# Running the experts by token parts, with the routing inside the first layer's last batches

### Which function is being tuned?

```python
x = x + jnp.tanh(g_xattn[0]) * _L0_xattn_ref(_layernorm(x), ctx, ctx, ...)   # 16 heads of 8
x = x + jnp.tanh(g_ffn[0])   * _L0_ffn_ref(_layernorm(x), ...)               # experts, below
x = x + jnp.tanh(g_xattn[1]) * _L1_xattn_ref(_layernorm(x), ctx, ...)        # 16 heads of 64, one k and v
x = x + jnp.tanh(g_ffn[1])   * _L1_ffn_ref(_layernorm(x), ...)

def _L0_ffn_ref(x, gate_w, gate_b, w1, b1, w2, b2):
    scores = softmax(x @ gate_w + gate_b)              # 8 experts
    topk_s, topk_i = jax.lax.top_k(scores, 2)
    wf = (one_hot(topk_i) * topk_s).sum(1)             # weight of each expert, 0 where not chosen
    for i in range(n_exp):                             # the last chosen expert wins
        wi = wf[:, i:i + 1]
        h = relu(xf * wi @ w1[i] + b1[i])              # 128 -> 512
        y = h @ w2[i] + b2[i]                          # 512 -> 128
        out = where(wi > 0, y, out)
```

### Which lines change?

The tokens form two parts: near (tiles 0 to 2) and far (tile 3). There are 16 rounds instead of eight: the eight experts over the near part, then the eight experts over the far part.

- The output projection of tiles 0 to 2 goes into batch 6, blocks 5 to 7; their residual and statistics into block 9; their normalisation, logits, routing and the weighing for the first two rounds into batch 7. The far part's projection, normalisation, logits and routing go between near rounds 0 to 5.
- ACT weighs the tokens, one instruction a tile; before, DVE weighed all tiles in one.
- Of the context statistics (13 pieces a batch), one batch is in the last attention batch instead of two, and seven between the near rounds instead of six.
- The first context's projection goes between rounds 7 to 9, its key transposes behind the first queries. Near tokens are normalised for the second layer during far round 9, and the far ones after the last round.
- Two loads on the SP queue change places.

```diff
-OUT_AT = ((8, 10, 14), (18, 20))
+OUT_AT = (18, 20)
-STATS_BY_EXPERT = (22, 10, 6, 10, 10, 10, 10)
+STATS_BY_ROUND = (8, 15, 15, 11, 9, 10, 14, 9)
+PARTS = (slice(0, 3), slice(3, 4))
+NEAR_OUT_AT, NEAR_X_AT, NEAR_READ_AT = (5, 6, 7), 9, 13
+NEAR_Z_AT, NEAR_LOGITS_AT, NEAR_BEST_AT, NEAR_WEIGHED_AT = (0, 2, 3), (4, 5, 7), 8, (18, 21, 23)
+FIRST_STATS_AT = 11
+FAR_OUT, FAR_Z, FAR_LOGITS, DISPATCH, BIAS = 0, 2, 3, 4, 5
+CONTEXT0_IN, T0_BANKS = (7, 8, 9), (5, 4, 5)
+ROUNDS = 2 * NE
...
-            copy_khi(0)
             fetch_stats(6)
             fetch_stats(7)
+            fetch_raw(2)
             late_weights()
+            copy_khi(0)
...
+            def attended(part):
+
+                ts = PARTS[part]
+                v.wait_ge(E["tanh_ready"], 1)
+                v.wait_ge(E["wo0_done"], part + 1)
+                src = (bank[6][0:RT, 0:3 * 128], bank[7][0:RT, 0:128])[part].rearrange("p (i d) -> p i d", d=128)
+                link(nc.vector.tensor_tensor(moe[:, ts], src, bo_bc[0:RT, None, :].broadcast_to([RT, ts.stop - ts.start, 128]), ALU.add))
+                link(nc.vector.scalar_tensor_tensor(x[:, ts], moe[:, ts], tgates[0:RT, 0:1], x[:, ts], ALU.mult, ALU.add))
+                statistics(x, ts, 1.0, EPS)
...
                     if L.n == 0 and isinstance(s, int) and s == B - 1:
-                        parts = [(b, k) for b in range(2) for k in range(NT + 1)]
-                        for b, k in parts[p * len(parts) // NH2:(p + 1) * len(parts) // NH2]:
-                            stats1(b, k)
+                        logits, best, second, winner = routing(0)
+                        if p == NEAR_Z_AT[0]:
+                            normalised(x, z, 1, PARTS[0])
+                        elif p == NEAR_LOGITS_AT[1]:
+                            logits()
+                        elif p == NEAR_BEST_AT:
+                            best()
+                            second()
+                            winner()
+                        if p >= FIRST_STATS_AT:
+                            stats1(0, p - FIRST_STATS_AT)
+                    if L.n == 0 and s == B - 2:
+                        if p == NEAR_OUT_AT[0] - 2:
+                            output_weights()
+                        elif p == NEAR_X_AT:
+                            attended(0)
...
-            weigh(0)
-            weigh(1)
-            parts = iter([(b, k) for b in range(2, B) for k in range(NT + 1)])
-            for e in range(NE):
-                if e + 2 < NE:
-                    weigh(e + 2)
-                if e < NE - 1:
-                    for _ in range(STATS_BY_EXPERT[e]):
+            attended(1)
+            logits, best, second, winner = routing(1)
+            parts = iter([(b, k) for b in range(1, B) for k in range(NT + 1)])
+            for r in range(ROUNDS):
+                part, e = divmod(r, NE)
+                if r < NE:
+                    for _ in range(STATS_BY_ROUND[r]):
-
-                if e < NE - 1:
-                    add_expert(e)
+                if r == FAR_LOGITS:
+                    logits()
+                elif r == FAR_LOGITS + 1:
+                    best()
+                elif r == FAR_LOGITS + 2:
+                    second()
+                    winner()
+                if e == NE - 1:
+                    tokens_added(part)
+                else:
+                    add_expert(r)
+                if r == FAR_OUT:
+                    normalised(x, z, 2, PARTS[1])
+                if e == BIAS + 1:
+                    add_bias(part)
+                if r in CONTEXT0_IN:
+                    item(A1, L1, "C", r - CONTEXT0_IN[0], 7, 0, 0)
+                if r - 1 in CONTEXT0_IN:
+                    low_half(0, r - 1 - CONTEXT0_IN[0])
+                if r == NE + 1:
+                    v.wait_ge(E["xw_ready"], NE)
+                    normalised(x, z, 3, PARTS[0])
+
+            for c in range(NCH):
+                item(A1, L1, "C", c, C1_SECOND[c], 1, 1)
+            v.wait_ge(E["xw_ready"], ROUNDS)
+            normalised(x, z, 4, PARTS[1])
...
+            def weigh(r):
+
+                ts, e = PARTS[r // NE], r % NE
+                a.wait_ge(E["weights_ready"], r // NE + 1)
+                need(a, E["xw_tr"], r - 1)
+                for i in range(ts.start, ts.stop):
+                    last = nc.scalar.activation(xw[:, r % 2, i, :], z[:, i, :], ACT.Identity, scale=sm[:, 6, i, e:e + 1])
+                done(last, "xw_ready")
+
+            def weighed(r):
+
+                a.wait_ge(E["xw_tr"], r + 1)
+                if r >= 2:
+                    a.wait_ge(E["up_done"], FC * (r - 2) + FC)
+                src = expert_columns(r)
+                done(nc.scalar.copy(src, bank[r % 2][:, 0:src.shape[1]]), "xwT_ready")
...
+                    if L.n == 0 and s == B - 2 and k == 2:
+                        a.wait_ge(moe_in, counts["moe_in"])
+                        done(nc.scalar.activation(tgates[:], gates[:], ACT.Tanh), "tanh_ready")
+                    if L.n == 0 and s == B - 1:
+                        if k == NEAR_Z_AT[2]:
+                            tokens(1, 0, bank[7][:, 0:3 * RT])
+                        elif k == NEAR_LOGITS_AT[2]:
+                            gate_exp(0)
+                        elif k == NEAR_WEIGHED_AT[0]:
+                            weigh(0)
+                        elif k == NEAR_WEIGHED_AT[0] + 1:
+                            weigh(1)
+                        elif k == NEAR_WEIGHED_AT[2]:
+                            weighed(0)
...
-                        a.wait_ge(E["expert_out"], e - 1)
-                    a.wait_ge(E["up_done"], FC * e + c + 1)
-                    done(nc.scalar.activation(hT[:, e % 2, c, :], bank[2 + c][:, 0:TOK], ACT.Relu,
+                    if c == 0 and r >= 2:
+                        a.wait_ge(E["expert_out"], r - 1)
+                    a.wait_ge(E["up_done"], FC * r + c + 1)
+                    done(nc.scalar.activation(hT[:, r % 2, c, ts.start * RT:ts.stop * RT], bank[2 + c][:, 0:n], ACT.Relu,
                                               bias=b1[:, e, c:c + 1]), "hidden_ready")
-                if e + 1 < NE:
-                    weighed(e + 1)
-                if e == 3:
-                    a.wait_ge(E["disp_tr"], 1)
-                    done(nc.scalar.copy(dispT, bank[7][0:NE, 0:TOK]), "dispT_ready")
-            for c in range(NCH):
-                item(A1, L1, "C", c, C1_SECOND[c], 1, 1)
-            a.wait_ge(E["tok_tr"], 3)
-            done(nc.scalar.activation(zT[:], bank[2][:, 0:TOK], ACT.Identity, bias=lng[:, 1:2], scale=lng[:, 0:1]), "zT_ready")
+                if r + 1 < ROUNDS:
+                    weighed(r + 1)
+                if r == FAR_Z:
+                    tokens(2, 1, bank[7][:, 0:RT])
+                elif r == FAR_LOGITS + 1:
+                    gate_exp(1)
+                if r + 2 < ROUNDS:
+                    weigh(r + 2)
+                if e == DISPATCH:
+                    a.wait_ge(E["disp_tr"], r // NE + 1)
+                    done(nc.scalar.copy(dispT[:, ts.start * RT:ts.stop * RT], bank[7][0:NE, 0:n]), "dispT_ready")
+                if r - 1 in CONTEXT0_IN:
+                    item(A1, L1, "C", r - 1 - CONTEXT0_IN[0], 7, 0, 0)
+            tokens(3, 0, bank[4][:, 0:3 * RT], True)
             for half in range(2):
                 a.wait_ge(E["q1_first"], half + 1)
                 done(nc.scalar.copy(QS[:, 0, half * HALF:half * HALF + HALF], bank[2 + half][:, 0:HALF]), "q1_first_hi")
+            for c in range(NCH):
...
+                    if L.n == 0 and s == B - 2:
+                        if p in NEAR_OUT_AT:
+                            output(NEAR_OUT_AT.index(p))
+                        elif p == NEAR_READ_AT - 1:
+                            pe.wait_ge(E["var_ready"], 2)
+                    if L.n == 0 and s == B - 1:
+                        if p == NEAR_Z_AT[1]:
+                            tokens(1, 0, bank[7])
+                        elif p == NEAR_LOGITS_AT[0]:
+                            logits(0)
+                        elif p == NEAR_WEIGHED_AT[1]:
+                            weighed(0)
...
+                dst = bank[6][0:RT, i * 128:i * 128 + 128] if i < NTT - 1 else bank[7][0:RT, 0:128]
-                pe.wait_ge(A0["normed"], 2 * i + 2)
+                pe.wait_ge(A0["normed"], 2 * i + 2 if i == NTT - 1 else B - 2)
+                nc.tensor.matmul(dst, bvb, woT[:], start=(i in (0, NTT - 1)), stop=False, skip_group_check=True)
                 for j in range(4):
-                    last = nc.tensor.matmul(bank[0][0:RT, i * 128:i * 128 + 128], O2[:, j, i * RT:i * RT + RT], wo0[:, j, :],
+                    last = nc.tensor.matmul(dst, O2[:, j, i * RT:i * RT + RT], wo0[:, j, :],
                                             start=False, stop=(j == 3), skip_group_check=True)
-                if i == NTT - 1:
+                if i >= NTT - 2:
...
-            pe.wait_ge(E["kv_copied"], 2)
```

(172 more changed lines are left out.)

183 lines of the change are left out of this document (75 added, 108 removed).

### What does the profiler show before the change?

The page is one execution under the profiler, slowest core; times in us unless marked ns, Lnnn a source line. Parts: engine busy times, 40 slices in busy tenths (PEclk is TensorE's granted clock), DMA queues, the critical chain, the costliest instruction groups (busy, mean ns, idle before and its releaser), DMA issues.

```text
span 615.7 us, 11796 instructions
## 1 busy us (share of the span) xinstructions
PE 539.5 (88%) x4378; PEld 311.6 (51%) x4378; DVE 449.3 (73%) x1000; ACT 313.1 (51%) x638; POOL 208.0 (34%) x232
## 2 busy tenths in 40 slices
PE   4779899999998957999797999999999999999452
PEld 2336467677666843877753335353535353335331
DVE  5877878877872775555776788888888888634766
ACT  3445676777777623443154464555554555543032
POOL 1400000000000422433201746767676667782100
PEclk9789999999999966999998999999999999999975
DMA  5341423754668234027120001010100000000000
GB/s 142 87 119 35 125 57 77 195 126 114 177 169 194 95 104 100 3 61 158 51 64 0 1 14 51 13 52 14 51 13 2 14 0 14 2 1 1 0 0 16
DMA packets 40480, 38.62 MB, mean 63 GB/s; under 512 B 16768, under 2 KB 32488, under 8 KB 40424
## 3 DMA queue, kind: packets, MB, share of 16 engines
q1 hardware_dynamic: 40424, 37.87, 23.6%
HBM read 26.42 MB, written 0.23 MB: 43 GB/s over the span
## 4 chain that ended last, share of the span: by engine, by line
PE 74%; DVE 16%; ACT 4%; issue 4%; POOL 1%; DMA 1%; SPq 0%; DVEq 0%; ACTq 0%; POOLq 0%
PE bank L1426 12%; PE bank L1359 10%; DVE mxc L716 6%; PE bank L1396 6%; PE bank L1414 6%; PE bank L1348 6%; PE bank L1398 5%; PE bank L1391 5%; PE bank L1565 5%; PE bank L1583 4%; PE bank L1341 4%; PE bank L1627 2%; PE bank L1663 2%; ACT P L1179 2%; PE bank L1321 1%
## 5 line engine op out<-in xcount | busy, mean ns | idle before, releaser
L716 DVE TENSOR_REDUCE mxc<-bank 128x1 f32<-128x500 f32 x336 | 213.5, 667 | 69.6 <-PE bank L1359 66.9
L1179 ACT ACTIVATE P<-bank 125x448 f32<-125x448 f32 x240 | 122.5, 546 | 60.8 <-PE bank L1398 38.3
L394 POOL TENSOR_TENSOR partial<-w,partial 125x448 f32<-125x448 f32 x72 | 84.4, 1196 | 11.1 <-ACT w L1179 8.4
L612 POOL TENSOR_TENSOR MB<-mx,mmask 128x224 bf16<-128x224 f32 x16 | 9.5, 596 | 213.4 <-DVE mx L722 182.2
L1396 PE MATMUL bank<-QS,KS 128*128 128x448 bf16 x192 | 69.1, 360 | 0.9 <-ACT QB L1160 0.9
L1391 PE MATMUL bank<-QS,KS 128*128 128x224 bf16 x384 | 66.1, 264 | 3.2 <-ACT P L1179 1.4
L1398 PE MATMUL bank<-QB,KS 128*128 128x448 bf16 x192 | 68.3, 356 | 0.0
L1359 PE MATMUL bank<-KS,QS 128*128 128x500 bf16 x168 | 62.4, 378 | 4.9 <-DVE mxc L716 4.7
L1179 ACT ACTIVATE w<-bank 125x448 f32<-125x448 f32 x96 | 49.5, 545 | 33.3 <-PE bank L1398 29.7
L394 POOL TENSOR_TENSOR partial<-P,partial 125x448 f32<-125x448 f32 x40 | 49.5, 1246 | 6.1 <-ACT P L1179 5.2
L1391 PEld LDWEIGHTS bank<-QS,KS 128*128 128x128 bf16 x384 | 32.6, 99 | 27.6 <-ACT P L1179 8.8
(11 more groups left out here) (211 smaller groups left out, 897.7 us busy)
## 6 DMA issues: line engine op xcount, KB each, us to landing
xT<-in_ctxT SPq DMA_DIRECT2D x16, 750.0 KB, 4.4
KS<-halves SPq DMA_DIRECT2D x48, 93.8 KB, 2.7
KS<-partial SPq DMA_DIRECT2D x32, 93.8 KB, 2.2
ctxN<-in_ctx SPq DMA_DIRECT2D x4, 750.0 KB
QS<-in_ctx SPq DMA_DIRECT2D x4, 750.0 KB
w<-in_L_ffn_w SPq DMA_DIRECT2D x2, 1024.0 KB
KS<-O SPq DMA_DIRECT2D x16, 93.8 KB, 2.2
KS<-KS SPq DMA_DIRECT2D x8, 187.5 KB, 2.5
```

Of the source, the lines that this page charges most:

```text
L394: unit.tensor_tensor(SP[:, half, :], a, other, ALU.add).then_inc(A[f"sum{half}"], 1)
L716: nc.vector.tensor_reduce(mxc[:, rt * NCH + j:rt * NCH + j + 1], bank[(c + par) % 2][:, 0:CH], AX.X, ALU.max)\
L1179: nc.scalar.activation(probabilities(L, k), score_bank[k % RING_S][0:KT, 0:HALF], ACT.Exp, scale=scale)\
```

### How long did it take before?

| what | before |
|---|---|
| median of 3 runs | 619.46 us (617.55 to 621.81) |
| the profiled execution's own time | 617.54 us |
| its span | 615.7 us |
| PE busy in the span | 539.5 us (88%) |
| DVE busy | 449.3 us (73%) |
| ACT busy | 313.1 us (51%) |
| POOL busy | 208.0 us (34%) |
| share of the chain of waits: PE, DVE, ACT, issue | 74%, 16%, 4%, 4% |

### Faster or slower?

Change in run time: +2.0%.

The changed kernel takes 631.54 us (median of 4 runs, 630.87 to 632.55) against 619.45 us before; the ratio is 1.0195 with a 95% interval of 1.0165 to 1.0224. It is about 12 us slower. The forecast was 606.5 us, faster.

A forecast was written before the change was run, and what follows sets the result against it. The prediction took TensorE to wait on latency at the seam between the layers and to be full after it. Gains of 24 us less losses of 11 us made 13 us, so 606.5 us, likely 599 to 614.

The forecast's parts named there:

- one more batch of statistics in a shorter stretch: 2.5 us: Expert rounds: DVE, busy 25.7 of 45.0 us, also takes the last tile's routing and these statistics; estimated loss 2.5 us.
- Gained: 21.7 us of gap: Seam between the layers: TensorE's wait from last value product to first expert product goes, 21.7 us gained.
- 3 us of half clock: First expert after the gap: it ran at half clock, 5.94 us against 3.01 us later; about 3 us gained.
- 2.5 us for ACT's extra work: Last attention batch: ACT, busy 12.4 of 15.0 us, gets some 3 us of weighing and copies; estimated loss 2.5 us.
- At 2.5 us, eight far rounds: Far expert rounds: each takes 2.5 us for 1.7 us of products because of handovers; eight lose an estimated 6 us.
- I estimate 4 us gained: Last down product to queries, 8.5 us before: three tiles are normalised during the far rounds; 4 us gained.
- 3.2 us for the projection: Between expert rounds: the first context's projection, formerly hidden by the gap, now costs 3.2 us.
- 1.5 us for transposes: First context's transposes, formerly hidden by the gap, now cost an estimated 1.5 us.
- The forecast's rival, far rounds at 4.2 us each: Far rounds: every handover exposed, 14 us more, about 620 us; no own chance, within 1% got 0.14.

### Why was the prediction wrong?

**The main cause of the 12 us.** The change took context 1's statistics out of the last attention batch, put context 0's behind the routing there, and left seven instead of six contexts for the near rounds. A load of a context needs its buffer's last statistics done, so contexts 2 and 3 were asked for at 216.65 and 234.1 us instead of at 205.4 and 208.9 us, and contexts 4 to 7 after them. DVE then waited for them (9.5 us for contexts 4 to 7, 1.5 us for context 3) with the expert sums queued behind, PE waited for DVE, and the near rounds took 63.4 us. With the loads of contexts 4 to 7 left out and DVE's work unchanged the kernel took 621.2 us instead of 631.5 us; with the statistics of contexts 0 and 1 put at the start of the last batch, and all loads present, 620.4 us (below: with the early statistics). The first leaves 1.8 us over the kernel before, the second 1.0 us.

**The step that failed.** The prediction priced the moved statistics as work of DVE ("one more batch of statistics in a shorter stretch: 2.5 us"). It read DVE's busy time, 25.7 of 45.0 us, and not what the statistics release. Their price was the later start of the loads: 11.1 us. The kernel before already had a sign of it: the statistics waited 2.4 us for a load there, so the loads had no slack to give. This step alone does not account for the miss: with it undone the kernel is even with the one before and not 13 us faster. Three more terms were off, as the sum below shows.

**The clock.** Part of the price came through PE's clock. Right behind a wait of 4.5 us at 250 to 254.5 us, in a stretch of mean granted clock 0.72 (252 to 264 us), the same up product took 4.51 us instead of 2.26 us, at 1.2 instead of 2.4 GHz. The Trainium skill, "TensorE: Matmul & The Clock Gate", section "HAM oscillation — how this bites in real kernels", describes a like case: products that come after PE's wait for a DMA run at half clock. This trace agrees, with 4.51 against 2.26 us, though PE waited here for a DVE step that stood behind a load. Not every wait did so: with the early statistics a wait of 3.5 us kept the full clock.

**The gap and the half clock.** "Gained: 21.7 us of gap" was right: the first up product followed the last value product at once, and took 2.68 us, near its 2.26 us at the full clock, where the first one before had taken 5.94 us for 3.01 us. But about half of the 3 us of half clock came back, most of it one step earlier, in the last products of the last batch (next point), and the last value product itself ended later.

**The first layer's end.** The prediction took 2.5 us for ACT's extra work (the weighing and the copies) in the last batch. The two last batches cost 6.9 us in the changed kernel: 5.3 us at the end of batch 6 (15.56 for 10.28 us), which the prediction did not have, and 1.7 us in the last one (22.57 for 20.91 us). Busy time by window (length, then busy us of PE, PEld, DVE, ACT and POOL, then the granted clock) of the changed kernel, batch 6's end and the last batch, and then of the last batch with the loads of contexts 4 to 7 left out:

```profile
184.37:199.93 15.56, 12.78 (x179) 10.97 (x179) 9.24 (x26) 6.63 (x17) 2.39 (x7) 1.00 0.79 171
199.93:222.50 22.57, 19.06 (x367) 13.90 (x367) 10.00 (x48) 18.22 (x44) 3.31 (x6) 0.94 0.24 88
```

```profile
198.08:219.40 21.32, 17.81 (x368) 13.23 (x368) 10.01 (x48) 18.23 (x44) 3.11 (x5) 1.00 0.24 86
```

The 1.7 us look like the size forecast, but are not the forecast's cause. With these loads left out the same last batch, with the same ACT work (18.2 us) and the same waits of PE for ACT (3.4 us), ran at the full clock and took 21.32 us. So all that the change did there, ACT's extra work among it, cost 0.4 us (21.32 for 20.91 us), and 1.25 us were half clock: the last products took 3.52 us (mean clock 0.59) for 2.27 us.

As for batch 6, three output projections moved there from the last batch. In the last batch they had filled PE's waits for ACT: PE is idle there for 3.5 us without them, 1.6 us before, and at the full clock the batch got no shorter. In batch 6 PE is full (9.74 of 10.28 us busy before), so they lengthen it. With four of five of these products left out, that stretch of batch 6 fell by 2.63 us, the whole of their time; 1.35 us for the scaled rows and 1.08 us for the statistics of x were waits of PE there.

**The rounds.** "At 2.5 us, eight far rounds" makes 20 us; they took 24.1 us, with PE busy 17.3 us, the first two of them slowed by the first context's projection. With the early statistics, putting that projection two rounds later took the kernel from 620.4 to 617.3 us; PE's waits for DVE stayed the same in sum there (8.1 for 8.5 us), but the clock around the end of the near rounds stayed at 1.00 instead of 0.79. Near rounds without most of the waits for loads took 51.1 to 52.3 us.

**The other end.** "I estimate 4 us gained" behind the experts: nothing was. The first queries do come sooner behind the last down product, 2.9 us instead of 8.5 us, since the normalisation is no longer on that path. But to the remaining queries 13.4 us passed before (297.5 to 311.0 us) and 14.3 us after: the key transposes of context 0 and DVE's values of the contexts took the gain back. PE was busy 10.9 of 14.3 us, and waited 2.5 us for DVE's values in one piece.

**The sum, redone.** The seam in four parts, us against the kernel before, from the profiled executions. The forecast's terms are put where they fall: the 2.5 us for DVE, 3.2 us for the projection and 3 us of half clock with the rounds, the 1.5 us for transposes with the last part.

| part | forecast | changed kernel | with the early statistics |
|---|---|---|---|
| end of batch 6 and the last batch | +2.5 | +6.9 | +7.2 |
| gap to the first up product | -21.7 | -21.7 | -21.7 |
| first up product to last down product | +8.7 | +25.7 | +14.7 |
| from there to the remaining queries | -2.5 | +0.9 | +0.9 |
| sum | -13.0 | +11.8 | +1.1 |
| measured, of the medians | | +12.1 | +1.0 |

The gap alone came as forecast. The waits for loads are the 11.0 us between the last two columns; of the miss of 14 us that stays without them, 4.7 us lie in the first layer's end, 6.0 us in the rounds and 3.4 us behind them. Of the 6.0 us in the rounds 2.8 us were half clock in that execution; how the rest divides was not tried. The forecast's rival, far rounds at 4.2 us each, was not it: they took 3.0 us.

### What carries over to other kernels?

Before moving work to an idle-looking place, list what its end releases: here a few microseconds of statistics freed the buffers of loads of 7.1 us each, and loads asked for 11 and 25 us later cost more than the work. When work moves from one stretch to another, ask which engine is full in each: the same three projections cost nothing that shows where PE waited for ACT, and their full length where PE was full. Reordering the queue did not help here, where the entries wait for one another through buffers; moving the work that frees the first buffers did. And a term that comes out at its forecast size can still have another cause: the last batch grew by 1.7 us for the 2.5 us forecast, and most of it was the clock.

### What did the runs show of the hardware that was not expected?

Context loads of 750 KB came at 98 to 109 GB/s, and loads in flight together landed one after another: those of contexts 3, 4 and 5 follow on the queue from 234.1 us, and DVE's waits for them ended at 243.9, 252.0 and 259.8 us.

Waits of PE had a second price through the clock: behind a wait of 4.5 us one group of up products took 2.25 us more than at the full clock. But neither the length of a wait nor the order of work settled whether the clock fell. At the end of the last batch PE had the same waits for ACT (0.74 and 0.93 us) in two runs; in the changed kernel the products behind them took 3.52 us at a mean clock of 0.59, and with the loads of contexts 4 to 7 left out 2.27 us at 1.00. With the early statistics the clock fell at a wait of 2.9 us and not behind one of 3.5 us soon after it. So a change of 1 to 3 us in one execution of these kernels can be the clock alone.
